# Gated cross-attention block: the attention tail by pairs of tiles

## The chip, the cores and the metric

The kernel runs on all 8 cores of one Trainium2 chip, one program per core, without communication. The metric is the device time of the slowest core in microseconds. A core has TensorE (PE, matmuls and transposes by matmul, results to the 8 banks of PSUM), VectorE (DVE), ScalarE (ACT), GpSimd (POOL, which does not reach PSUM) and SyncE (SP), which here issues all DMAs. Each engine works its own queue in order; semaphores order the engines among each other.

## The reference

Input x has 128 batches of 64 tokens of 128 numbers; the context has the same shape.

```python
x = x + tanh(g_xattn[0]) * xattn(layernorm(x), ctx, ctx, W_q, W_k, W_v, W_o, pos_q, pos_k, mask)
x = x + tanh(g_ffn[0]) * ffn(layernorm(x), gamma, beta, w_q, keys, key_in, key_out)

# xattn: 16 heads of 8
scores = Q @ K.T / sqrt(8) - slope[head] * (pos_q - pos_k), masked
e = exp(scores - max(scores))
attn = e / (1 + sum(e))
out = (attn @ V) @ W_o.T
# ffn: batch norm over ALL tokens, query projection, top-8 of two key sets, top-8 of their sums,
#      gelu(x . key_in[idx]) * softmax(scores), summed over key_out[idx]
```

Note the 1 in the denominator. The batch norm of the FFN needs the mean and variance over all 8192 tokens, so every core computes the attention of all of them, and the FFN only for its own 1024.

## The kernel before

The 8192 tokens are 64 tiles of 128 (two batches each); four tiles are a group, so there are 16 groups. The attention is a loop of 68 steps, written out by hand in the same way for each engine: `step(k)` lists what the engine does in step k for several tiles at once, each at another stage. With g, s = divmod(k, 4), s is the place of the step in its group.

TensorE in step k: the scores of tile k (`scores`, L893; a mask matmul per half that also opens the accumulation, then 16 matmuls into banks 3 and 4); the values of tile k - 2 (`values`, L922; 16 matmuls of probabilities by V with a column of ones appended, so that each head gives 8 numbers and the sum of its e, into bank 7); the output projection of tile k - 4 (`attn_wo`, L939, float32, into bank 7 at another place); the transposes of the probabilities of tile k - 1 (`probs_T`, L912, into banks 5 and 6); the transpose of the attention of tile k - 3 (`attn_turn`, L934, bank 0). Behind them comes one piece for the group two ahead: the query projection (s = 0, bank 1), the key projection (s = 1, bank 2), the values' projection (s = 2, bank 1), and at s = 3 the transposes of z of two groups back (`z_turn`, L883, bank 1; z is the normalised x after attention) and of x of three groups ahead (`x_turn`, L851, bank 2).

VectorE in step k: the row maximum of the scores (L1212) and the two subtractions (`shifted_scores`, L1184); the residual of tile k - 4 (`residual`, L1202); the division of tile k - 2 (`attended`, L1192: add one, reciprocal, product, each behind a semaphore of the one before); the layer norm's statistics of the new x of tile k - 4 (`x2_stats`, L1106) and of x of tile k + 16 (`x_stats`); at s = 3 z's statistics (`z_statistics`, L1144). Residual and statistics of a tile come in the same step.

ScalarE in step k first does one piece of projection work, then copies the transposed probabilities of tile k - 1 out of PSUM (L761, two halves), exponentiates tile k (L766, two halves), and copies the transposed attention of tile k - 3 (`attn_out`, L719). The projection work, with g, s = divmod(k - 1, 4): query (s = 0), key (s = 1), V in four pieces and the context's split into two float16 parts, `c_high` (s = 2), the copy of x's transposes, `x_out`, and of z (s = 3; z only for the core's own two groups).

GpSimd in one iteration per group: finishes layer norm statistics (`ln_variance`, which waits for `stat1_ok` and `stat2_ok` of VectorE, and `ln_root`), normalises z of two groups back, takes the low parts of q and k of the group two ahead, normalises x of three ahead, makes the mask term, and the low part of the context. The query and key parts then go through DRAM: SP stores them and loads them again in the layout that the score matmuls read, 13 loads per group, in the order of one list (L422 to L439), each behind its waits.

After step 67 TensorE multiplies the FFN's query weights with its keys (`ffn_keys`, L944), transposes the last group of z, and the batch norm follows from the statistics of all groups; then come the expert stages of the FFN.

A bank of PSUM that holds something for one engine is written again only after that engine has signalled: in `values` the waits are these.

```python
                pe.wait_ge(e_T_sb, 2 * i + 2)
                pe.wait_ge(v_sb, g + 1)
                wait(pe, attn_ok, i)
                wait(pe, x2_ok, min(i - 2, T - 4))
```

## Time and profile before

| | |
|---|---|
| median of 3 runs | 444.15 us (443.67 to 453.74) |
| profiled execution | 444.02 us, span of its slowest core 441.9 us |
| spans of the 8 cores | 433.5 to 441.9 us |
| first reduction of the attention (VectorE) | 35.1 us |
| last reduction | 290.7 us |
| last transposes of z begin | 309.1 us |
| busy | PE 350.3 us (79%), DVE 378.6 (86%), ACT 262.9 (59%), POOL 239.3 (54%) |
| chain that ended last, by engine | PE 38%, DVE 30%, ACT 17%, issue 10%, POOL 2%, DMA 2% |

The shares of the whole span are an average over three stages: the start until 40 us, the attention until 300 us, the FFN after it. Between 200 and 220 us, in the midst of the attention, PE is busy 19.26 us of 20, DVE 19.00, ACT 17.50 and POOL 15.90, at a granted clock of 1.00, which is TensorE's 2.4 GHz. "PE" counts matmuls, whose modelled ends overlap the next one; the distance between two starts says more than a busy share. In a timeline, equal neighbours are merged into one row with their count, and what stands in brackets is the idle time before a row and who ended it.

### The profile page before, as it was taken

To read this page: it belongs to the slowest core of one execution; us is meant where nothing else is said; L and a number is where in the kernel's file an instruction comes from. 1 tells how busy PE (TensorE), PEld (TensorE's weight loads), DVE (VectorE), ACT (ScalarE), POOL (GpSimd) and SP (SyncE) were. 2 spreads that over 40 slices of the span, in tenths; PEclk is the share of its full clock that TensorE was granted. 3 is DMA by queue.
4 is the path that set the end of the run, shared out by engine and by line. 5 is a ranking of instruction groups with operands and counts; after the bars stand their busy time and mean duration, and the time that the engine had idled before them with its cause. 6 is when DMAs were issued, how large, how long until landed. Compare 5 with 4: busy or idle time off the path is not lost.

```text
span 441.9 us, 15057 instructions; the slowest of 8 cores (433.5 to 441.9 us)
## 1 busy us (share of the span) xinstructions
PE 350.3 (79%) x5684; PEld 287.4 (65%) x5684; DVE 378.6 (86%) x1305; ACT 262.9 (59%) x561; POOL 239.3 (54%) x495
## 2 busy tenths in 40 slices
PE   0468999999999998999999988888694131749885
PEld 0225787787887786787787877778472031639875
DVE  5448899998999999899999989973599999999972
ACT  2147888987888887888988885550474111311110
POOL 5841758887788878778778735425113654100000
PEclk9999999998899999999999999996699565657669
DMA  6546743854754764753553435400000000000000
GB/s 166 134 126 184 197 147 73 203 139 95 180 128 86 182 151 86 180 145 104 138 130 97 115 110 118 165 3 1 1 1 1 1 1 1 1 4 1 15 15 25
DMA packets 54487, 40.33 MB, mean 91 GB/s; under 512 B 7440, under 2 KB 46352, under 8 KB 54416
## 3 DMA queue, kind: packets, MB, share of 16 engines
q1 hardware_dynamic: 54416, 39.38, 35.4%
q8 instruction: 46, 0.75, 0.8%
q14 instruction: 25, 0.20, 0.2%
HBM read 29.92 MB, written 9.18 MB: 88 GB/s over the span
## 4 chain that ended last, share of the span: by engine, by line
PE 38%; DVE 30%; ACT 17%; issue 10%; POOL 2%; DMA 2%; SPq 0%; ACTq 0%; DVEq 0%; POOLq 0%
PE PS L918 8%; PE PS L930 8%; ACT AR L766 5%; DVE A L1269 5%; PE PS L942 4%; PE PS L862 4%; DVE AR L1339 4%; ACT AR L709 4%; ACT AR L761 4%; DVE AR L1189 3%; DVE AR L1212 3%; PE PS L902 2%; PE PS L870 2%; DVE AR L1326 2%; PE PS L1077 2%
## 5 line engine op out<-in xcount | busy, mean ns | idle before, releaser
L761 ACT ACTIVATE AR<-PS 128x512 f32<-128x512 f32 x128 | 69.6, 595 | 42.8 <-PE PS L918 42.3
L1212 DVE TENSOR_REDUCE AR<-PS 128x16 f32<-128x1024 f32 x64 | 77.7, 1214 | 9.8 <-PE PS L908 9.7
L1189 DVE TENSOR_TENSOR AR<-PS,AR 128x512 f32<-128x512 f32 x128 | 82.5, 686 | 2.2
L930 PE MATMUL PS<-AR 128*64 128x18 f32 x2048 | 72.3, 213 | 13.9 <-ACT AR L761 6.6
L930 PEld LDWEIGHTS PS<-AR 128*64 128x64 f32 x2048 | 66.7, 139 | 18.9 <-ACT AR L761 11.3
L766 ACT ACTIVATE AR<-AR 128x512 f32<-128x512 f32 x128 | 73.6, 631 | 0.0
L918 PE MATMUL PS<-idf,AR 128*128 128x128 f32 x512 | 68.4, 278 | 0.7 <-issue 0.7
L918 PEld LDWEIGHTS PS<-idf,AR 128*128 128x128 f32 x512 | 59.6, 144 | 1.0 <-issue 0.8
L508 POOL TENSOR_SCALAR AR<-X,ln_mean,ln_rstd 128x128 f32<-128x128 f32 x114 | 49.9, 449 | 1.7
L1269 DVE TENSOR_TENSOR A<-AR,iota 128x4096 f16<-128x4096 f16 x16 | 36.9, 2309 | 0.0
L839 ACT ACTIVATE AR<-PS 128x512 f16<-128x512 f32 x16 | 9.4, 595 | 41.0 <-PE PS L1058 41.0
L942 PE MATMUL PS<-AR 128*128 128x128 f32 x128 | 31.9, 332 | 2.2 <-DVE X L1205 0.7
L908 PEld LDWEIGHTS PS<-AR 64*128 64x128 f16 x1024 | 27.9, 113 | 6.9 <-issue 0.5
L535 POOL TENSOR_SCALAR AR<-AR 128x512 bf16<-128x512 int32 x16 | 31.2, 1953 | 1.4
L491 POOL TENSOR_TENSOR ln_pow<-ln_var,minus_half 128x8 f32<-128x8 f32 (+1 forms) x19 | 27.9, 1467 | 1.5
L908 PE MATMUL PS<-AR 64*128 64x64 f16 x1024 | 28.6, 195 | 0.0
L902 PE MATMUL PS<-idb,AR 64*128 64x512 bf16 x128 | 26.9, 398 | 1.7 <-DMA AR<-q_d 1.3
L1058 PEld LDWEIGHTS PS<-AR,A 64*128 64x128 f16 x1024 | 18.6, 114 | 14.8 <-DVE A L1269 12.4
L1058 PE MATMUL PS<-AR,A 64*128 64x16 f16 x1024 | 19.8, 176 | 10.3 <-DVE AR L1378 9.2
L1027 PE MATMUL PS<-idh,planes 128*128 128x128 f16 x80 | 8.1, 295 | 24.4 <-POOL planes L636 13.3
L870 PE MATMUL PS<-A 128*128 128x512 f16 x48 | 14.5, 416 | 15.0 <-DVE A L1161 12.0
L529 POOL TENSOR_TENSOR A<-AR,A 128x512 f16<-128x512 f32 x13 | 15.1, 1164 | 19.7 <-ACT AR L683 19.7
(132 smaller groups left out, 748.9 us busy)
## 6 DMA issues: line engine op xcount, KB each, us to landing
AR<-k_d SPq DMA_DIRECT2D x96, 64.0 KB, 3.1
AR<-q_d SPq DMA_DIRECT2D x96, 64.0 KB, 4.2
X<-in_x SPq DMA_DIRECT2D x8, 512.0 KB, 9.2
AR<-in_ctx_T SPq DMA_DIRECT2D x16, 256.0 KB, 5.6
AR<-in_mask_T SPq DMA_DIRECT2D x8, 512.0 KB, 6.8
k_d<-AR SPq DMA_DIRECT2D x16, 256.0 KB, 2.9
q_d<-AR SPq DMA_DIRECT2D x16, 256.0 KB, 3.6
AR<-kpos_d SPq DMA_DIRECT2D x16, 128.0 KB, 5.2
```

The costliest lines, as they stand in the source:

```text
L508: pool.tensor_scalar(dst[:, t, :], X[:, G4 * g + t, :], ln_mean[:, n % 2, i:i + 1], ln_rstd[:, n % 2, i:i + 1], ALU.add, ALU.mult).then_in ...
L761: act.activation(e_sb[:, 512 * n:512 * n + 512], PS[:, 5 + n, :], ACT.Copy).then_inc(e_T_sb, 1)
L766: act.activation(e[:, 512 * n:512 * n + 512], e[:, 512 * n:512 * n + 512], ACT.Exp, scale=1.0 / SCORE).then_inc(probs, 1)
L902: pe.matmul(PS[:, 3 + n, :].rearrange("p (h k) -> p h k", k=S), mb[par][r, t], idb[r, r].unsqueeze(1).broadcast_to([64, HG, S]), start=Tru ...
L908: last = pe.matmul(PS[:, 3 + n, S * h:S * h + S], Qp[par][r, h].rearrange("p c s t -> p (c s) t")[:, :, t], Kp[par][r, h, t], start=False, ...
L918: last = pe.transpose(PS[:, 5 + n, c * P:c * P + P], E[i % 2][:, 2 * p:2 * p + 2, :].rearrange("p h k -> p (h k)"), idf)
L930: last = pe.matmul(PS[64 * c:64 * c + 64, 7, 18 * p:18 * p + 18], ET[i % 2][:, p, 64 * c:64 * c + 64], Vt[g % VBUFS][:, t, c, p], start=Tr ...
L942: pe.matmul(wo_place(i), aT, WoT, start=True, stop=True).then_inc(wo_ok, 1)
L1058: last = pe.matmul(PS[:, 2 * (n % RING) + a, 2 * LO * t:2 * LO * t + 2 * LO], A[r, n % A_SLOTS, u, :, k], Bm[p % 2].rearrange("p u c l k - ...
L1189: dve.tensor_tensor(E[i % 2][:, hs, :], PS[:, 3 + n, :].rearrange("p (h k) -> p h k", k=S), rows(smax[:, hs], S), ALU.subtract).then_inc(s ...
L1212: dve.tensor_reduce(smax, PS[:, 3:5, :].rearrange("p b (h k) -> p (b h) k", k=S), AX.X, ALU.max).then_inc(max_ok, 1)
L1269: dve.tensor_tensor(A[:, n % A_SLOTS], of_unit(hi16[:, p], gi).unsqueeze(2).broadcast_to(shape), iota.unsqueeze(1).broadcast_to(shape), AL ...
```

## The change

The tail of the attention, from the values to the residual, goes by pairs of tiles. Pair pr holds tiles 2 pr and 2 pr + 1 and has one bank, 7 or 0 in turn: first the values of both (columns 0 to 287), then, in their place, the two transposes (0 to 255), and the output projection of both (256 to 511).

- The denominator's one is added by TensorE: a matmul of the identity with a row pattern of eight zeros and a one opens the accumulation of a pair, and the values add to it. VectorE's addition is gone, and a reciprocal of 32 replaces two of 16.
- The output projection takes the attention and W_o as two float16 parts each, three products for each tile. ScalarE's copy out of PSUM gives the high part, a new VectorE instruction (`attn_low`, between the reduction and the subtractions of odd steps) the low part. The projection of a pair is issued in step 2 pr + 5, behind the probabilities' transposes.
- The values of an even tile wait for the residual of the pair before the last (`x2_ok`), which VectorE does at the end of the odd step before. The wait for `attn_ok` is gone.
- VectorE does the division and the residual in odd steps. The statistics of the new x and of x come in even steps, two at a time; those of tiles 58 to 61 in step 65, of 62 and 63 in step 67.
- z is turned in a group's first step, for the group three back, between the values and the transposes of attention, into bank 2, behind the copy of x out of the same bank; its statistics move to the first step too. The turn of group 14 comes in step 67.
- ScalarE splits the context one step later, in the step of `x_out` and ahead of it.
- The mask's factor -1e30 moves from GpSimd's mask term into the identity that TensorE multiplies it with.

```diff
-        def wo_place(i):
-
-            return PS[:, 7, 2 * P:3 * P] if i < T - 4 else PS[:, 4, 0:P]
+        def tail_bank(pr):
+
+            return (7, 0)[pr % 2]
+
+        def wo_place(pr):
+
+            return PS[:, tail_bank(pr), 2 * P:4 * P]
...
-            for m in (idf, idb, idh):
-                pool.affine_select(out=m, in_=m, compare_op=ALU.not_equal, fill=1.0, base=0,
+            for m, fill in ((idf, 1.0), (masked, MASKED), (idh, 1.0)):
+                pool.affine_select(out=m, in_=m, compare_op=ALU.not_equal, fill=fill, base=0,
                                    pattern=[[-1, P]], channel_multiplier=1).then_inc(ids, 1)
 
+            pool.memset(one_more[:, 0:HD], 0.0).then_inc(ids, 1)
+            pool.memset(one_more[:, HD:HD + 1], 1.0).then_inc(ids, 1)
...
-                pool.tensor_scalar(mb[g % 2], maskI[:, n % MASK_SLOTS, at:at + G4], 0.0, MASKED, ALU.is_equal,
-                                   ALU.mult).then_inc(mask_ok, 1)
+                pool.tensor_scalar(mb[g % 2], maskI[:, n % MASK_SLOTS, at:at + G4], 0.0, None, ALU.is_equal).then_inc(mask_ok, 1)
...
-            def attn_out(i):
-                wait(act, attn_T, i + 1)
-                wait(act, wo_ok, i)
-                act.activation(aT, PS[:, 0, 0:P], ACT.Copy).then_inc(attn_T_sb, 1)
+                    act.activation(ZT[:, GT * g:GT * g + GT], PS[:, 2, :], ACT.Copy).then_inc(z_sb, 1)
+
+            def attn_out(pr):
+                wait(act, attn_T, pr + 1)
+                wait(act, wo_ok, pr)
+                act.activation(aP[:, 0], PS[:, tail_bank(pr), 0:2 * P], ACT.Copy, scale=ATTN_SCALE).then_inc(attn_hi, 1)
...
                     if s == 2 and g + 2 < NG:
                         v_out(g + 2)
-                    if s == 2 and g + 3 < NG:
+                    if s == 3 and g + 3 < NG:
                         c_high(g + 3)
-                    if s == 3 and g + 3 < NG:
                         x_out(g + 3)
-                    if s == 3 and g >= 2:
-                        z_out(g - 2)
+                    if s == 0 and g >= 3:
+                        z_out(g - 3)
...
-                if 3 <= k < T + 3:
-                    attn_out(k - 3)
+                if 4 <= k < T + 3 and k % 2 == 0:
+                    attn_out(k // 2 - 2)
...
-                wait(pe, attn_ok, i)
-                wait(pe, x2_ok, min(i - 2, T - 4))
+                if i % 2 == 0:
+                    wait(pe, x2_ok, i // 2 - 1)
+                    pe.matmul(PS[:, tail_bank(i // 2), 0:2 * (HD + 1) * H].rearrange("p (n e) -> p n e", e=HD + 1), idh,
+                              one_more.unsqueeze(1).broadcast_to([P, 2 * H, HD + 1]), start=True, stop=False, skip_group_check=True)
+                at = (HD + 1) * H * (i % 2)
                 for p in range(HP):
                     for c in range(2):
-                        last = pe.matmul(PS[64 * c:64 * c + 64, 7, 18 * p:18 * p + 18], ET[i % 2][:, p, 64 * c:64 * c + 64],
-                                         Vt[g % VBUFS][:, t, c, p], start=True, stop=True)
+                        last = pe.matmul(PS[64 * c:64 * c + 64, tail_bank(i // 2), at + 18 * p:at + 18 * p + 18],
+                                         ET[i % 2][:, p, 64 * c:64 * c + 64], Vt[g % VBUFS][:, t, c, p], start=False, stop=True,
+                                         skip_group_check=True)
                 last.then_inc(av_ok, 1)
 
-            def attn_turn(i):
-                pe.wait_ge(attn_ok, i + 1)
-                wait(pe, attn_T_sb, i)
-                pe.transpose(PS[:, 0, 0:P], attn[:, i % 2].rearrange("p h d -> p (h d)"), idf).then_inc(attn_T, 1)
-
-            def attn_wo(i):
-                pe.wait_ge(attn_T_sb, i + 1)
-                wait(pe, x2_ok, i)
-                pe.matmul(wo_place(i), aT, WoT, start=True, stop=True).then_inc(wo_ok, 1)
+            def attn_turn(pr):
+                pe.wait_ge(attn_ok, pr + 1)
+                for j in range(2):
+                    last = pe.transpose(PS[:, tail_bank(pr), P * j:P * j + P], attn[:, j].rearrange("p h d -> p (h d)"), idf)
+                last.then_inc(attn_T, 1)
+
+            def attn_wo(pr):
+                if pr == 0:
+                    pe.wait_ge(wkv_ok, 3)
+                pe.wait_ge(attn_lo, pr + 1)
+                for j in range(2):
+                    for of_a, of_w in PRODUCTS:
+                        last = pe.matmul(wo_place(pr)[:, P * j:P * j + P], aP[:, of_a, P * j:P * j + P], WoP[:, of_w],
+                                         start=(of_a, of_w) == PRODUCTS[0], stop=(of_a, of_w) == PRODUCTS[-1])
+                last.then_inc(wo_ok, 1)
...
-                if 4 <= k:
-                    attn_wo(k - 4)
+                if s == 0 and g >= 3:
+                    wait(pe, x_T_sb, min(NG, g + 3))
+                    z_turn(g - 3)
+                if 4 <= k < T + 3 and k % 2 == 0:
+                    attn_turn(k // 2 - 2)
                 if 1 <= k < T + 1:
                     probs_T(k - 1)
-                if 3 <= k < T + 3:
-                    attn_turn(k - 3)
+                if 5 <= k and k % 2 == 1:
+                    attn_wo((k - 5) // 2)
                 if s == 0 and g + 2 < NG:
+                    wait(pe, v_sb, g + 2)
+                    project_q(g + 2)
+                if s == 1 and g + 2 < NG:
                     wait(pe, z_stat, g - 2)
                     wait(pe, z_sb, min(OG, g - 2))
-                    project_q(g + 2)
-                if s == 1 and g + 2 < NG:
                     project_k(g + 2)
                 if s == 2 and g + 2 < NG:
                     pe.wait_ge(q_hi, g + 3)
                     project_v(g + 2)
-                if s == 3 and g >= 2:
-                    wait(pe, v_sb, min(NG, g + 3))
-                    wait(pe, z_stat, g - 2)
-                    z_turn(g - 2)
+                if k == T + 3:
+                    z_turn(NG - 2, 1)
...
+            weight_parts(WoP, WoT)
             dve.wait_ge(gates_ok, 1)
+            ch.link(dve.tensor_scalar(gates[:, 2:3], gates[:, 2:3], 1.0 / (ATTN_SCALE * CTX_W_SCALE), None, ALU.mult))
...
-            def attended(i):
-                dve.wait_ge(av_ok, i + 1)
-                o = PS[:, 7, 0:144].rearrange("p (h e) -> p h e", e=HD + 1)
-                dve.tensor_scalar(den, o[:, :, HD], 1.0, None, ALU.add).then_inc(den_ok, 1)
-                dve.wait_ge(den_ok, 2 * i + 1)
-                dve.reciprocal(den, den).then_inc(den_ok, 1)
-                dve.wait_ge(den_ok, 2 * i + 2)
-                wait(dve, attn_T, i - 1)
-                dve.tensor_tensor(attn[:, i % 2], o[:, :, 0:HD], rows(den, HD), ALU.mult).then_inc(attn_ok, 1)
-
-            def residual(i):
-                dve.wait_ge(wo_ok, i + 1)
-                xi = X[:, i:i + 1, :]
-                dve.scalar_tensor_tensor(xi, wo_place(i).unsqueeze(1), gates[:, 2:3], xi, ALU.mult,
+            def attended(pr):
+                dve.wait_ge(av_ok, 2 * pr + 2)
+                o = PS[:, tail_bank(pr), 0:2 * (HD + 1) * H].rearrange("p (t h e) -> p t h e", t=2, e=HD + 1)
+                dve.reciprocal(den, o[:, :, :, HD]).then_inc(den_ok, 1)
+                dve.wait_ge(den_ok, pr + 1)
+                wait(dve, attn_T, pr)
+                dve.tensor_tensor(attn, o[:, :, :, 0:HD], rows(den, HD), ALU.mult).then_inc(attn_ok, 1)
+
+            def attn_low(pr):
+                dve.wait_ge(attn_hi, pr + 1)
+                dve.scalar_tensor_tensor(aP[:, 1], PS[:, tail_bank(pr), 0:2 * P], ATTN_SCALE, aP[:, 0], ALU.mult,
+                                         ALU.subtract).then_inc(attn_lo, 1)
+
+            def residual(pr):
+                dve.wait_ge(wo_ok, pr + 1)
+                xi = X[:, 2 * pr:2 * pr + 2, :]
+                dve.scalar_tensor_tensor(xi, wo_place(pr).rearrange("p (t d) -> p t d", t=2), gates[:, 2:3], xi, ALU.mult,
                                          ALU.add).then_inc(x2_ok, 1)
 
             def step(k):
@@ -1211,30 +1235,39 @@
                     dve.wait_ge(scores_ok, k + 1)
                     dve.tensor_reduce(smax, PS[:, 3:5, :].rearrange("p b (h k) -> p (b h) k", k=S), AX.X,
                                       ALU.max).then_inc(max_ok, 1)
+                if k % 2 == 1 and 5 <= k:
+                    attn_low(k // 2 - 2)
                 if k < T:
                     shifted_scores(k)
                 if k == 0:
                     c_low(2)
-                if 4 <= k < T:
-                    residual(k - 4)
-                if 2 <= k < T + 2:
-                    attended(k - 2)
-                if k >= T:
-                    residual(k - 4)
+                if k % 2 == 1 and 3 <= k < T + 2:
+                    attended(k // 2 - 1)
+                if s == 0 and g >= 3:
+                    z_statistics(g - 3)
+                if k % 2 == 1 and 5 <= k:
+                    residual(k // 2 - 2)
                 if s == 0:
                     wait(dve, var_ok, min(g + 1, NG + 1))
-                if 4 <= k:
-                    x2_stats(k - 4)
-                for i in ((k,), (k,), (k, k + 1), ())[s]:
-                    if i + 2 * XPIECE < T:
+                if k % 2 == 0 and 6 <= k < T:
+                    for i in (k - 6, k - 5):
+                        x2_stats(i)
+                if k == T + 1:
+                    for i in range(T - 6, T - 2):
+                        x2_stats(i)
+                if k == T + 3:
+                    for i in range(T - 2, T):
+                        x2_stats(i)
+                if k % 2 == 0 and k + 2 * XPIECE < T:
+                    for i in (k, k + 1):
                         x_stats(i + 2 * XPIECE)
-                if s == 3 and g >= 2:
-                    z_statistics(g - 2)
+                if k == T + 3:
+                    z_statistics(NG - 2, 1)
```

## Rows read from the trace of the kernel before

**Rows 1.** Timeline of VectorE, one group of tiles (start, duration, ..., [idle before]).
```profile
199.54 1.21 DVE L1212 TENSOR_REDUCE AR<-PS 128x16 f32<-128x1024 f32 x1
200.78 1.29 DVE L1189 TENSOR_TENSOR AR<-PS,AR 128x512 f32<-128x512 f32 x2
201.99 0.34 DVE L1205 SCALAR_TENSOR_TENSOR X<-PS,gates,X 128x128 f32<-128x128 f32 x1
...
202.73 0.29 DVE L1200 TENSOR_TENSOR attn<-PS,AR 128x128 f32<-128x128 f32 x1
...
203.66 1.23 DVE L1212 TENSOR_REDUCE AR<-PS 128x16 f32<-128x1024 f32 x1 [0.25 <-PE PS L908]
...
215.66 1.21 DVE L1212 TENSOR_REDUCE AR<-PS 128x16 f32<-128x1024 f32 x1
```

**Rows 2.** Timeline of TensorE in the same group, same columns.
```profile
202.01 1.02 PE L862 MATMUL PS<-AR 128*128 128x512 f32 x2
202.97 0.39 PE L902 MATMUL PS<-idb,AR 64*128 64x512 bf16 x2
...
203.55 1.11 PE L930 MATMUL PS<-AR 128*64 128x18 f32 x32
...
204.92 1.04 PE L918 MATMUL PS<-idf,AR 128*128 128x128 f32 x8
205.79 0.27 PE L937 MATMUL PS<-idf,attn 128*128 128x128 f32 x1
205.90 0.81 PE L870 MATMUL PS<-A 128*128 128x512 f16 x3
```

**Rows 3.** Timeline of ScalarE in the same group, same columns.
```profile
205.62 1.08 ACT L761 ACTIVATE AR<-PS 128x512 f32<-128x512 f32 x2 [0.63 <-PE PS L918]
206.59 1.15 ACT L766 ACTIVATE AR<-AR 128x512 f32<-128x512 f32 x2
207.63 0.28 ACT L722 ACTIVATE AR<-PS 128x128 f32<-128x128 f32 x1
...
211.65 1.61 ACT L709 ACTIVATE AR<-PS 64x256 f32<-64x256 f32 x4
213.29 0.63 ACT L682 ACTIVATE A<-AR 128x512 f16<-128x512 f32 x1
...
214.47 1.08 ACT L761 ACTIVATE AR<-PS 128x512 f32<-128x512 f32 x2
...
216.63 0.61 ACT L676 ACTIVATE AR<-PS 128x512 f32<-128x512 f32 x1
```

**Rows 4.** Instructions by line and form, VectorE (| busy us, mean ns of one).
```profile
L1384 DVE SCALAR_TENSOR_TENSOR AR<-PS,gates,X 128x256 f32<-128x256 f32 x4 | 1.9, 480 | 4.0 <-PE PS L1077 4.0
...
L1371 DVE RECIPROCAL AR<-AR 128x32 f32<-128x32 f32 x1 | 0.4, 353 | 0.0
```

**Rows 5.** Timeline of GpSimd at the end of attention.
```profile
294.55 0.20 POOL L474 TENSOR_TENSOR ln_mean<-ln_in 128x4 f32<-128x4 f32 x1 [9.33 <-DVE ln_in L1110]
...
298.47 1.74 POOL L508 TENSOR_SCALAR AR<-X,ln_mean,ln_rstd 128x128 f32<-128x128 f32 x4
```

**Rows 6.** Timeline of TensorE at the end of attention.
```profile
301.57 1.06 PE L890 MATMUL PS<-idf,AR 128*128 128x128 f32 x4
...
309.11 1.09 PE L890 MATMUL PS<-idf,AR 128*128 128x128 f32 x4
```

**Rows 7.** Timeline of VectorE at the end of attention.
```profile
290.72 1.21 DVE L1212 TENSOR_REDUCE AR<-PS 128x16 f32<-128x1024 f32 x1
```

**Rows 8.** Timeline of GpSimd, the group of rows 1.
```profile
199.54 0.22 POOL L474 TENSOR_TENSOR ln_mean<-ln_in 128x8 f32<-128x8 f32 x1
...
210.11 0.88 POOL L508 TENSOR_SCALAR AR<-X,ln_mean,ln_rstd 128x128 f32<-128x128 f32 x2
```

**Rows 9.** Timeline of SP's DMA issues, the group of rows 1.
```profile
202.29 3.82 SPq L381 DMA_DIRECT2D AR<-q_d  x6
```

**Rows 10.** DMA issues of the page (count, KB each, us to landing).
```profile
AR<-q_d SPq DMA_DIRECT2D x96, 64.0 KB, 4.2
```

More of the change, by code:

```diff
@@ L56 @@
 CTX_W_SCALE = 2.0 ** 6
+ATTN_SCALE = 2.0 ** 4
 K_SCALE = QK_SCALE / (CTX_SCALE * CTX_W_SCALE)
@@ L130, in gated_block @@
         idf = sb("idf", [P, P])
-        idb = sb("idb", [P, P], BF16)
+        masked = sb("masked", [P, P], BF16)
         idh = sb("idh", [P, P], F16)
@@ L150, in gated_block @@
         ln_b = sb("ln_b", [P, 2 * G4])
+        one_more = sb("one_more", [P, HD + 1], F16)
         minus_half = sb("minus_half", [P, 1])
@@ L203, in gated_block @@
         smax = carve([P, H])
-        den = carve([P, H])
-        aT = carve([P, P])
+        den = carve([P, 2, H])
+        aP = carve([P, 2, 2 * P], F16)
         A32 = A.rearrange("p s u v t -> p (s u v t)").bitcast(F32)
@@ L219, in gated_block @@
         WvP = zcarve([P, 2, D], F16)
+        WoP = zcarve([P, 2, D], F16)
         carve, at = carver(AR, WORDS)
@@ L268, in gated_block @@
         e_T, e_T_sb, av_ok, den_ok, attn_ok = (sem(n) for n in ("e_T", "e_T_sb", "av_ok", "den_ok", "attn_ok"))
-        attn_T, attn_T_sb, wo_ok, x2_ok = (sem(n) for n in ("attn_T", "attn_T_sb", "wo_ok", "x2_ok"))
+        attn_T, attn_hi, attn_lo, wo_ok, x2_ok = (sem(n) for n in ("attn_T", "attn_hi", "attn_lo", "wo_ok", "x2_ok"))
         z_T, z_sb, z_stat, bn_ok = (sem(n) for n in ("z_T", "z_sb", "z_stat", "bn_ok"))
@@ L848, in _ @@
         def _(pe):
-            pe.wait_ge(ids, 6)
+            pe.wait_ge(ids, 9)
             def x_turn(g, bank=2):
@@ L881, in project_v, with z_turn @@
                 last.then_inc(v_ps, 1)
-            def z_turn(g, bank=1):
+            def z_turn(g, bank=2):
                 if g < NG - 1:
@@ L902, in scores @@
                     pe.matmul(PS[:, 3 + n, :].rearrange("p (h k) -> p h k", k=S), mb[par][r, t],
-                              idb[r, r].unsqueeze(1).broadcast_to([64, HG, S]), start=True, stop=False, skip_group_check=True)
+                              masked[r, r].unsqueeze(1).broadcast_to([64, HG, S]), start=True, stop=False, skip_group_check=True)
                 for h in range(HG):
@@ L1003, in _ @@
             ffn_keys()
-            z_turn(NG - 1, 2)
+            z_turn(NG - 1)
             def expert_in(m):
@@ L1106, in x2_stats @@
             def x2_stats(i):
-                dve.wait_ge(x2_ok, i + 1)
+                dve.wait_ge(x2_ok, i // 2 + 1)
                 n, slot = z_stats_at(i // G4)
@@ L1142, in k_low, with z_statistics @@
                 last.then_inc(k_sb, 1)
-            def z_statistics(g, bank=1):
+            def z_statistics(g, bank=2):
                 dve.wait_ge(z_T, g + 1)
@@ L1236, in _ @@
             last_normalise()
-            z_statistics(NG - 1, 2)
+            z_statistics(NG - 1)
             dve.wait_ge(z_stat, NG)
```

5 lines of the change are left out of this document (2 added, 3 removed).

## The prediction

> **What bounds the kernel now.** I read the busy shares of the engines first, then the timeline of each engine over one undisturbed group of four tiles, where the reader is to look at gaps and at what ended them. A group takes 16.12 us, from the reduction at 199.54 to the one at 215.66, and VectorE waits in it once, 0.25 us for the scores [rows 1]. TensorE follows closely behind [rows 2], and ScalarE has the most slack: it waits 0.63 us per step for the transposed probabilities [rows 3]. So VectorE is the bound, and TensorE is a few tenths of a microsecond from being it. Durations below are from start to start where rows allow it; an instruction's busy time is some 0.08 us longer, since the next one starts inside it (two subtractions are 1.29 busy, 1.20 from start to start [rows 1]).
>
> **What the change saves on VectorE.** Per pair go two additions of one, two small reciprocals, two products and two residuals; in come one reciprocal of 32, one product of 256, one residual of 256 and a new low part of 256. The reciprocal of 32 took 0.35, the residual form on 256 columns 0.48 [rows 4]; the product is 0.29 for 128 columns [rows 1] plus 128 more columns, 0.42. From start to start: reciprocal 0.38 (its reader waits for it), product 0.34, residual 0.40, low part 0.37 (bounds 0.30 and 0.45: its form doesn't occur before with these operands). The odd step, which now holds the whole tail, is reduction 1.13, low part 0.37, subtractions 1.20, reciprocal 0.38, product 0.34, residual 0.40: 3.82. The even step is 1.24 + 1.20 + four statistics at 0.20, or 3.24, and 0.60 more with z statistics. A group is then 14.7 us of VectorE's work, over 1 us less than now. TensorE's six half-width products replace four passes (about 0.4 for 0.66 per pair) and the ones matmul adds 0.14 (0.1 to 0.25).
>
> The rows give the reciprocal 0.35 us for 32 elements, and it reads SBUF there. The Trainium skill, "VectorE: DVE Perf Modes", section on the TRN2 errata, states 120 cycles plus one per element for a PSUM source, which for 32 elements is an estimate of 0.16 us. By the Trainium skill's figure the group below would be 16.86 and the total 2 us less. I take the row, since it is the same operation and size.
>
> **What the change adds: two new waits, on TensorE.** First, the values of an even tile wait for the residual of the pair that last used the bank. That residual is the last VectorE instruction of the preceding odd step, where until now the values waited only for the product of the tile before. Second, the z turn stands in a group's first step, between the values and the transposes of attention and probabilities, in bank 2. It waits for ScalarE's copy of x, which comes in the same step behind the exponentials of the step before and, newly, behind the split of the context. Queued behind it on TensorE are the probabilities' transposes, for which ScalarE's next copies wait, the query projection, and the next scores, for which VectorE waits.
>
> This closes a loop of one group, which I add up from the z turn to the next one:
> - z turn 4 transposes at 0.11, attention 2 more (0.22), probabilities 0.87, query projection 0.96, scores until the next reduction 0.69 [rows 2]: 3.18.
> - That reduction (odd step) until the residual is signalled: 1.13 + 0.37 + 1.20 + 0.38 + 0.34 + 0.48, and 0.14 until TensorE moves: 4.04.
> - Even tile: ones 0.14, values 1.04, attention's transposes 0.22: 1.40.
> - Transposes of the probabilities until ScalarE's first copy 0.70, then two copies 0.97, exponentials 1.04, copy of a pair 0.26 (0.28 busy for one tile now), the four pieces of V 1.64, copies 0.97, exponentials 1.04, context split 1.18, copy of x 0.61 and 0.03 to TensorE [rows 2, 3]: 8.44. ScalarE waits nowhere in this stretch: shifted scores and transposes are ready earlier.
>
> Sum 17.06, against 16.12: +0.94 per group, for the 11 groups 3 to 13, which have both a z turn and a copy of x: **+10.3 us**. VectorE then idles about 2 us per group: its saving is lost.
>
> **The end of attention.** The statistics of tiles 58 and 59 now come at step 65, those of 59 until now at step 63; GpSimd cannot normalise group 14 before, TensorE cannot turn it, and the FFN keys and the last turn stand behind that turn in its queue. From the last reduction: residual out and values of 62 at 4.05; ones and values 1.18, z turn 0.44, attention 0.22, then 0.70 to ScalarE: 6.6; the second half's copy is out at 7.7; values of 63 1.1; reciprocal, product, residual 1.11; two statistics 0.48: 10.4. GpSimd needs 3.92 from there to the first normalised tile and 1.74 for four [rows 5], and starts 0.15 late: 16.2. The turn of group 14 and the keys take 7.54, from 301.57 to 309.11 [rows 6]: the last turn starts at 23.8. Now it starts 309.11 - 290.72 = 18.4 after the last reduction [rows 6, 7]. **+5.4 us**, and all that follows is in series with it.
>
> **The rest.** In the start, weight parts and a gate factor put three small instructions before VectorE's first reduction: +0.5. Groups 1 and 2 have no z turn and so no stall: by the same sums 15.7, together -1. In the last two groups no projections are left; VectorE's old work of 15.0 per group falls to some 14.4, and 10.8 to 10.5 in the last three steps: -1. GpSimd: the statistics that it waits for come about 4 us later in a group. Its chain from there to the last normalised x takes 210.99 - 199.54 = 11.45 with a wait of 1.08 in it [rows 8], so x is ready 14.4 to 15.5 after the group's first reduction, and the turn of x is issued at 17.06 - 0.69 - 0.44 = 15.9: hidden, barely; without that cover up to 1 us per group. SP: the low parts of q and k are out 2 to 4 us later, and so are 13 operand loads, which SP issues in order. Today the last issue ends at 206.1 [rows 9], lands 4.2 later [rows 10], and the scores want it about 215: 4 to 5 us of cover, 1 to 2 after. The mask term loses one of two operations, on GpSimd's slack: 0.
>
> Sum: 10.3 + 5.4 + 0.5 - 1 - 1 = +14.2. The profiled execution is 444.02 us (span 441.9), 0.1 below the median of the runs shown, so its sum needs no shift: **458 us**. Its own range is 452 to 463: 0.3 us per group for the estimated pieces, 1 us at the end.
>
> **Rivals.**
> 1. ScalarE keeps up and the z turn does not wait. The first wait alone then gives 4.04 + 1.40 + 0.87 + 0.74 + 0.69 = 7.74 for steps 1 and 2 and 8.40 (z turn, query projection) for steps 3 and 0: 16.14, as now. With the end and the rest: 444 + 5.4 - 1.5 = 448. For it: ScalarE's slack today. Against: the waits that make this slack sit behind the same TensorE transposes that the even step delays, and V's copies and the split follow without a pause.
> 2. Faster: VectorE stays the bound, and the group follows its work, 14.7 plus today's gap of 0.3: 15.0, or -1.1 over 13 groups, and 444 + 5.4 - 14 = 435 to 437. Its place is the even step: it decides if the values can start before the residual is out and the copy of x is out 2 us earlier than I add up. For it: VectorE waits only 0.25 us in today's group. Against: the loop has no VectorE idle time to give back; it is over 2 us too long.
> 3. The operand loads or the turn of x lose their cover, and each group waits another 0.5 to 1 us: 464 to 470. For it: 1 us of cover is little. Against: the group that grows gives some back.
>
> **How the numbers follow.** Forecast 0.56, rival 1 0.21, rival 2 0.13, rival 3 0.10. The range 441 to 463 leaves out rival 3, most of rival 2 and little else. Two per cent, about what a measurement of this kernel tells from no change, is 8.9 us, so slower begins at 453.0 and faster ends at 435.3. Slower: nearly all of the forecast and rival 3, 0.61. Faster: half of rival 2, 0.07. Within: 0.32.
>
> **What would show it.** In groups 3 to 13 a gap of 0.7 to 0.9 us on TensorE ahead of the z turn, released by ScalarE's copy of x; one of 0.3 to 0.5 ahead of the values of even tiles, released by the residual; VectorE waiting 1 us or more for the scores of a group's second step; reductions 17 us apart every fourth. At the end, 3 us or more of TensorE waiting for GpSimd ahead of the turn of group 14, and the last turn 23 to 24 us after the last reduction. The forecast is wrong if reductions stand 16.2 us apart or less, or if the z turn starts without a wait.

## The result, and the profile after

The changed kernel takes **465.64 us** (463.69 to 466.14, 4 runs) against 444.40 for the kernel before in the same comparison: 1.0475 times as long, 95% interval 1.0433 to 1.0518. It is slower by 21.2 us, where 14.2 were forecast. Some executions of a kernel fall into a slower state, so below a time is the median of all its executions, while a ratio (with its 95% interval) compares undisturbed ones alone. The profiled execution took 466.14 us, the span of its slowest core (core 3) is 464.3.

The stages, as means over the eight cores of the two profiled executions:

| stage | before, us | after, us | difference | forecast |
|---|---|---|---|---|
| until the first reduction | 34.1 | 35.1 | +0.9 | +0.5 |
| groups 0 to 13 | 227.3 | 237.7 | +10.3 | +9.3 |
| groups 14 and 15, to the last reduction | 25.8 | 28.2 | +2.4 | -1 |
| last reduction to the last turn of z | 17.5 | 24.6 | +7.0 | +5.4 |
| the rest (batch norm, FFN) | 133.2 | 134.7 | +1.4 | 0 |

They add up to the +22.1 by which the mean span grew (438.0 to 460.2). The first row can't be told from chance: the eight cores of one execution differ in it by 3.4 us before and 4.5 after.

From the page of the kernel after, parts 1 and 5 (busy us and share; then busy, mean ns, idle before and its releaser):

```profile
PE 358.2 (77%) x5780; PEld 290.5 (63%) x5780; DVE 366.8 (79%) x1180; ACT 260.1 (56%) x529; POOL 231.8 (50%) x497
...
L1236 DVE TENSOR_REDUCE AR<-PS 128x16 f32<-128x1024 f32 x64 | 78.0, 1219 | 37.0 <-PE PS L915 36.9
```

VectorE's work did fall, from 378.6 us to 366.8, but its reductions now wait 36.9 us for scores, where before they waited 9.7 us. What TensorE waits for in the whole span (us in total, times, longest), the three rows of its waits that belong to the change:

```profile
PE PS L935 <- DVE X L1229: 14.9, 28, 1.7
...
PE PS L897 <- ACT AR L684: 6.6, 11, 0.6
...
PE PS L897 <- POOL AR L517: 4.3, 1, 4.3
```

L935 is the matmul of ones ahead of an even tile's values, which waits for the residual (L1229); L897 is the z turn, which waits for ScalarE's copy of x (L684), in 11 groups, and once at the end for GpSimd's normalisation (L517). TensorE's timeline around the first step of a steady group (start, duration, what, in brackets the idle time before):

```profile
206.16 0.30 PE L935 MATMUL PS<-one_more,idh 128*128 128x288 f16 x1 [0.56 <-DVE X L1229]
206.38 1.11 PE L940 MATMUL PS<-AR 128*64 128x18 f32 x32
208.14 0.66 PE L897 MATMUL PS<-idf,AR 128*128 128x128 f32 x4 [0.64 <-ACT AR L684]
```

ScalarE's timeline just there shows no gap; the two halves of the context split (L690, L691) stand ahead of the copy of x:

```profile
206.45 0.63 ACT L690 ACTIVATE A<-AR 128x512 f16<-128x512 f32 x1
206.97 0.63 ACT L691 ACTIVATE AR<-AR 128x512 f32<-128x512 f32 x1
207.49 0.59 ACT L684 ACTIVATE AR<-PS 128x512 f32<-128x512 f32 x1
209.54 1.09 ACT L768 ACTIVATE AR<-PS 128x512 f32<-128x512 f32 x2 [1.46 <-PE PS L925]
```

And VectorE pays in the step after, where before it waited once per group for 0.25 us [rows 1]:

```profile
205.19 0.42 DVE L1219 TENSOR_TENSOR attn<-PS,AR 128x256 f32<-128x256 f32 x1
205.54 0.47 DVE L1229 SCALAR_TENSOR_TENSOR X<-PS,gates,X 128x256 f32<-128x256 f32 x1
...
211.37 1.23 DVE L1236 TENSOR_REDUCE AR<-PS 128x16 f32<-128x1024 f32 x1 [1.07 <-PE PS L915]
```

Every fourth reduction comes 17.11 us later: the median of groups 8 to 13 on all cores, with 17.06 forecast. Further on in TensorE's timeline stand the even tile's values, the transposes behind them, and the next group's z turn:

```profile
215.38 0.30 PE L935 MATMUL PS<-one_more,idh 128*128 128x288 f16 x1 [0.42 <-DVE X L1229]
...
216.92 1.04 PE L925 MATMUL PS<-idf,AR 128*128 128x128 f32 x8
...
225.24 0.66 PE L897 MATMUL PS<-idf,AR 128*128 128x128 f32 x4 [0.64 <-ACT AR L684]
```

The end of attention on core 3, TensorE (the last reduction starts at 303.30):

```profile
316.38 0.82 PE L957 MATMUL PS<-A,AR 128*128 128x128 f16 x6 [1.06 <-DVE AR L1223]
321.47 1.11 PE L897 MATMUL PS<-idf,AR 128*128 128x128 f32 x4 [4.27 <-POOL AR L517]
322.38 6.87 PE L967 MATMUL PS<-A 128*128 128x32 f32 x32
329.06 1.09 PE L897 MATMUL PS<-idf,AR 128*128 128x128 f32 x4
```

and GpSimd, idle for 15.75 us until the statistics of tiles 58 to 61 come:

```profile
315.76 0.20 POOL L483 TENSOR_TENSOR ln_mean<-ln_in 128x4 f32<-128x4 f32 x1 [15.75 <-DVE ln_in L1129]
...
319.68 1.74 POOL L517 TENSOR_SCALAR AR<-X,ln_mean,ln_rstd 128x128 f32<-128x128 f32 x4
```

### The profile page after: what moved, and what is told of

Same layout as the page of the kernel before. It is cut to its first block, busy times and chain, and to the rows that moved or that the text cites. A ratio compares the mean times of both kernels' runs of the same rounds, so it can differ in the third digit from the quotient of the medians.

```text
span 464.3 us, 14856 instructions; the slowest of 8 cores (455.6 to 464.3 us)
## 1 busy us (share of the span) xinstructions
PE 358.2 (77%) x5780; PEld 290.5 (63%) x5780; DVE 366.8 (79%) x1180; ACT 260.1 (56%) x529; POOL 231.8 (50%) x497
## 4 chain that ended last, share of the span: by engine, by line
PE 32%; DVE 32%; ACT 19%; issue 9%; DMA 3%; POOL 3%; SPq 1%; ACTq 0%; DVEq 0%; POOLq 0%
ACT AR L773 6%; PE PS L925 6%; DVE AR L1210 6%; PE PS L940 5%; ACT AR L768 4%; DVE A L1302 4%; DVE AR L1372 4%; PE PS L1096 3%; PE PS L869 3%; ACT AR L717 3%; PE PS L897 3%; DVE AR L1236 2%; DVE AR L1359 2%; PE PS L948 2%; DVE attn L1219 2%
## 5 line engine op out<-in xcount | busy, mean ns | idle before, releaser
L1236 DVE TENSOR_REDUCE AR<-PS 128x16 f32<-128x1024 f32 x64 | 78.0, 1219 | 37.0 <-PE PS L915 36.9
L925 PE MATMUL PS<-idf,AR 128*128 128x128 f32 x512 | 70.9, 283 | 0.0
L940 PEld LDWEIGHTS PS<-AR 128*64 128x64 f32 x2048 | 65.1, 138 | 8.7 <-issue 4.8
L517 POOL TENSOR_SCALAR AR<-X,ln_mean,ln_rstd 128x128 f32<-128x128 f32 x114 | 49.9, 449 | 1.7
L1302 DVE TENSOR_TENSOR A<-AR,iota 128x4096 f16<-128x4096 f16 x16 | 36.9, 2308 | 0.0
L909 PE MATMUL PS<-masked,AR 64*128 64x512 bf16 x128 | 28.1, 393 | 8.9 <-DMA AR<-q_d 6.1
L915 PE MATMUL PS<-AR 64*128 64x64 f16 x1024 | 29.6, 195 | 0.0
L483 POOL TENSOR_TENSOR ln_mean<-ln_in 128x8 f32<-128x8 f32 (+1 forms) x19 | 4.1, 215 | 50.7 <-DVE ln_in L1129 42.6
L909 PEld LDWEIGHTS PS<-masked,AR 64*128 64x128 bf16 x128 | 7.4, 93 | 33.7 <-issue 22.9
L1077 PEld LDWEIGHTS PS<-AR,A 64*128 64x128 f16 x1024 | 18.6, 114 | 14.6 <-DVE A L1302 12.9
L1046 PE MATMUL PS<-idh,planes 128*128 128x128 f16 x80 | 8.7, 309 | 23.8 <-POOL planes L644 13.3
L717 ACT ACTIVATE AR<-PS 64x256 f32<-64x256 f32 x64 | 25.3, 396 | 0.6
```

What stands on the lines that cost most here:

```text
L517: pool.tensor_scalar(dst[:, t, :], X[:, G4 * g + t, :], ln_mean[:, n % 2, i:i + 1], ln_rstd[:, n % 2, i:i + 1], ALU.add, ALU.mult).then_in ...
L717: last = act.activation(Vt[g % VBUFS][64 * h2:64 * h2 + 64, :, c, :, (HD + 1) * h2:(HD + 1) * h2 + HD], src[:, :, :, h2, :], ACT.Copy, sca ...
L909: pe.matmul(PS[:, 3 + n, :].rearrange("p (h k) -> p h k", k=S), mb[par][r, t], masked[r, r].unsqueeze(1).broadcast_to([64, HG, S]), start= ...
L915: last = pe.matmul(PS[:, 3 + n, S * h:S * h + S], Qp[par][r, h].rearrange("p c s t -> p (c s) t")[:, :, t], Kp[par][r, h, t], start=False, ...
L925: last = pe.transpose(PS[:, 5 + n, c * P:c * P + P], E[i % 2][:, 2 * p:2 * p + 2, :].rearrange("p h k -> p (h k)"), idf)
L940: last = pe.matmul(PS[64 * c:64 * c + 64, tail_bank(i // 2), at + 18 * p:at + 18 * p + 18], ET[i % 2][:, p, 64 * c:64 * c + 64], Vt[g % VB ...
```

## The experiments

Theory A is the prediction's: a loop of one group through the z turn and ScalarE, a shorter one through the residual, and late statistics at the end. Twelve kernels were run; "group" is the median of groups 8 to 13 over the eight cores, and ratios are to the kernel before in the same comparison.

**1. Copy of x ahead of the context split** (ScalarE, s = 3).

```diff
-                        c_high(g + 3)
                         x_out(g + 3)
+                        c_high(g + 3)
```

> The change with two of ScalarE's instructions exchanged: in the step in which it copies x, that copy now goes ahead of the split of the context instead of behind it. Theory A (two loops): the z turn waits for ScalarE's copy of x at the end of a loop of one group, 17.06 us; the split's 1.18 us leave that loop, which falls to 15.88, below the other loop (values of an even tile wait for the residual), which I add up to 16.14. So groups 3 to 13 fall from 17.11 to 16.1 to 16.3, the wait ahead of the z turn is gone or under 0.1 us, and the time is 465.6 - 10 = 455 to 457. Rival B (TensorE itself is the bound, through six products per pair and the matmul of ones): the group stays at 17.1, the idle time moves to another instruction, 465. Rival C (the lower TensorE clock in single steps is what costs): under 3 us.

Measured: 460.7 us, 1.034 (1.026 to 1.042); the group is 16.40. TensorE on core 6:

```profile
206.61 0.30 PE L935 MATMUL PS<-one_more,idh 128*128 128x288 f16 x1 [0.38 <-DVE X L1229]
206.84 1.11 PE L940 MATMUL PS<-AR 128*64 128x18 f32 x32
207.88 0.66 PE L897 MATMUL PS<-idf,AR 128*128 128x128 f32 x4
```

The wait ahead of the z turn is gone, the one for the residual is left and sets the group: 16.40 where I had added up 16.14. Rival B (TensorE the bound) falls, and so does rival C, which had under 3 us. The time fell by 5 us and not by 10: 0.7 per group instead of 0.95, in fewer groups (3 still takes 17.1 and 5 takes 18.0), and five cores have one group of 17.7 to 19.2 besides.

**2. z turn back in the fourth step, bank 1**, with its copy and statistics.

```diff
-                if s == 0 and g >= 3:
-                    wait(pe, x_T_sb, min(NG, g + 3))
-                    z_turn(g - 3)
...
+                if s == 3 and g >= 2:
+                    wait(pe, v_sb, min(NG, g + 3))
+                    wait(pe, z_stat, g - 2)
+                    z_turn(g - 2, 1)
```

> The change with the z turn put back where it stood before: last in a group's fourth step, in bank 1, with its copy and its statistics; all else as in the change. Theory A: the loop through the z turn is gone; what stays is the loop through the residual, 4.04 + 1.40 + 0.87 + 0.96 + 0.69 for the pair with the query projection and 7.74 for the other, 15.7 per group, and a copy of x that the query projection now waits for, 15.5. Groups 3 to 13 take 15.7 to 16.1, the time is 451 to 455. If the z turn's place is not what costs (rival B), 464 to 466. In neither case the end of attention changes by more than 1 us.

Measured: 453.33 us, 1.021 (1.015 to 1.027), group 15.97. This one edit gives back 12 of the 21 us. TensorE on core 4, the first steps of both pairs of a group:

```profile
213.19 0.30 PE L935 MATMUL PS<-one_more,idh 128*128 128x288 f16 x1
...
221.26 0.30 PE L935 MATMUL PS<-one_more,idh 128*128 128x288 f16 x1 [0.42 <-DVE X L1227]
```

The z turn now stands at the end of the step ahead of the first of these rows, which shows no wait: it fills the time in which TensorE waited for the residual there.

**3. Residual ahead of the next pair's reciprocal and product** (VectorE, odd steps).

```diff
+                if k % 2 == 1 and 5 <= k:
+                    residual(k // 2 - 2)
                 if k % 2 == 1 and 3 <= k < T + 2:
                     attended(k // 2 - 1)
...
-                if k % 2 == 1 and 5 <= k:
-                    residual(k // 2 - 2)
```

> The change with VectorE's residual of the odd step ahead of the reciprocal and the product of the next pair instead of behind them. Theory A: both loops pass through the residual and lose 0.38 + 0.34 = 0.72 us; the z turn's loop gives groups of 16.34 instead of 17.06, the last two groups, which have the residual's loop alone, lose 0.72 per pair (15.53 to some 14.3 for four steps, 11.42 to some 10.5 for three). Time 465.6 - 8.5 - 2 = 455. Rival D (the z turn's wait is set by ScalarE's own work and not by the even step's delay): the wait for the residual shrinks, the wait ahead of the z turn grows by as much, the group stays at 17.1, and only the last two groups gain: 463.

Measured: 456.76 us, 1.027 (1.020 to 1.035). Groups lie between 16.25 and 16.7, some at 18; group 14 takes 14.48 (15.53 in the change), the last three steps 10.66 (11.42). Rival D falls: the residual lies on the z turn's loop as well. The group lost some 0.5 us rather than the 0.72 added up; on core 5 the wait ahead of the z turn grew from 0.64 to 0.88, so a part of rival D's reasoning holds.

**4. Statistics of tiles 58 and 59 two steps earlier.**

```diff
+                if k == T - 1:
+                    for i in range(T - 6, T - 4):
+                        x2_stats(i)
                 if k == T + 1:
-                    for i in range(T - 6, T - 2):
+                    for i in range(T - 4, T - 2):
```

> The change with the statistics of tiles 58 and 59 at the end of VectorE's step 63 (right behind their residual) instead of step 65. Theory A (end of attention): GpSimd normalises group 14 some 6 us earlier, its turn stands at its place in TensorE's queue without a wait, 12.6 us after the last reduction instead of 16.8; the last turn then comes 19 to 20.5 after it instead of 24.4, and the time falls by 4 to 5.5 us to 460 to 462. Rival E (the last group's own normalisation is as late and holds the last turn): under 1.5 us.

Measured: 459.38 us, 1.034 (1.027 to 1.041): 6 us less than the change. Core 4, last reduction at 296.07:

```profile
309.49 0.82 PE L957 MATMUL PS<-A,AR 128*128 128x128 f16 x6 [0.94 <-DVE AR L1223]
310.10 1.06 PE L897 MATMUL PS<-idf,AR 128*128 128x128 f32 x4
310.96 6.88 PE L967 MATMUL PS<-A 128*128 128x32 f32 x32
317.64 1.09 PE L897 MATMUL PS<-idf,AR 128*128 128x128 f32 x4
```

The turn of group 14 no longer waits, and rival E falls. On four cores the last turn comes 19.4 after the last reduction, as expected. On core 4 and three others it comes 21.1 to 21.9 after it: on core 4, values and transposes ahead of it took nearly twice as long (1.90 instead of 1.11 for the values of a tile, in the same timeline). In the mean the last turn is 4.1 us sooner (20.5 after the last reduction, 24.6 in the change); the rest of the 6 us lies in stages that this edit leaves alone.

**5. Both 1 and 3.**

> The change with both of the single edits: ScalarE's copy of x ahead of the context split, and VectorE's residual ahead of the next pair's reciprocal and product. Alone they gave groups of 16.40 (the loop through the residual, then the longest) and of 16.26 to 16.65 (the loop through the z turn). Theory A: together the z loop has 17.06 - 1.18 - 0.72 = 15.2, the residual's loop 16.40 - 2 times 0.72 = 15.0; VectorE's work is 14.7 and TensorE, with an even step of 3.9 and an odd one of 3.8, gives 15.4. So groups of 15.3 to 15.7, and some 449 us: the two gains add to more than either. If the two waits were one cost counted twice, the group stays at 16.3 and the time at 456.

Measured: 452.71 us, 1.014 (1.008 to 1.020). In time the gains nearly add, 4.9 and 8.9 alone and 12.9 together. But the group is 16.27, not 15.3 to 15.7, and 16.3 is what the other reading, one cost counted twice, had given; run 10 decides between them. TensorE's first mask matmul of a group waits 0.8 us for "issue", that is for something the profile does not name. GpSimd's timeline on core 4 names it, beside TensorE's:

```profile
217.06 1.51 POOL L544 TENSOR_SCALAR AR<-AR 128x512 bf16<-128x512 int32 x1
...
218.68 0.39 PE L909 MATMUL PS<-masked,AR 64*128 64x512 bf16 x2 [0.82 <-issue]
```

L544 is the mask term, the last link of GpSimd's chain: it ends at 218.57, and the scores start 0.11 later. This is a third loop (theory F): statistics to mask term 11.8, then scores, reduction, subtractions and the next statistics 4.5: 16.3. The prediction had put the mask term at nothing, "on GpSimd's slack"; for the change itself, whose group is longer, that holds (run 11), and it fails as soon as the group is to be under 16.3.

**6. The denominator's one on VectorE again.**

```diff
-                    pe.matmul(PS[:, tail_bank(i // 2), 0:2 * (HD + 1) * H]..., idh, one_more..., start=True, stop=False)
...
+                dve.tensor_scalar(den, o[:, :, :, HD], 1.0, None, ALU.add).then_inc(den_ok, 1)
```

> The change with the one of the denominator added on VectorE again: no matmul of ones on TensorE, and ahead of each pair's reciprocal an addition on 32 elements. Theory A: the even tile's values start after the residual as before, so TensorE's chain loses 0.23 us in an even step, VectorE's odd step gains 0.3 to 0.4, and both lie on the loop: the group becomes 17.1 to 17.3, the time 466 to 468. If the matmul of ones were what makes TensorE late (rival B), the group falls by 0.3 or more: 460 to 462.

Measured: 467.32 us (1.048, 1.042 to 1.055), group 17.11. Where the loop through the z turn sets the period, this part of the change is worth nothing either way; in a kernel with another bound it was not tried.

**7. Edits 2, 3 and 4 together.**

> The change with three edits: z turn back in the fourth step (alone: groups of 15.97, 453.3 us), residual ahead of the reciprocal and product, statistics of tiles 58 and 59 in step 63 (alone: the last turn 2.8 us sooner, 459.4 us). Theory A: in the run with the z turn back, the values waited for the residual in one step of four, 0.42 us, which goes; then TensorE's order of work gives 15.4 to 15.6. 453.3 - 11 times 0.42 - 0.8 in the last two groups - 4.8 at the end = 443, about the kernel before; VectorE is the bound in the last two groups only. If the saving on VectorE were lost for another reason than these waits, the group stays at 15.9 and the time at 447 or above.

Measured: 442.09 us, **0.992** (0.989 to 0.996): 0.8% less than the kernel before, with an interval that leaves out 1. The group is 15.72, a little over the 15.4 to 15.6 expected; GpSimd's loop without z's statistics in it, 11.8 + 3.9, adds up to as much, and runs 9 and 12 test that.

**8. As 7, with the FFN keys spread over steps 57 to 63.**

> As the kernel with three edits, and the 16 FFN key products spread over steps 57, 59, 61 and 63 (into bank 2, which is free by then; the last turn goes to bank 3) instead of between the last two z turns. Theory A: the keys take 7.1 us between the last two turns, at the lower TensorE clock; without them the last turn waits for GpSimd's normalisation of group 15, some 18 us after the last reduction instead of 21.6. The steps that take the keys grow by 0.15 each. 443 - 3.6 + 0.6 = 440, below the kernel before. If the last group's statistics and normalisation are later than I think, the last turn waits for them and nothing is gained: 443.

Measured: 459.63 us, 17.5 more than 7. Two rows of TensorE's timeline on core 4:

```profile
270.56 2.35 PE L972 MATMUL PS<-A 128*128 128x32 f32 x10 [10.35 <-DMA A<-in_keys_T]
...
314.10 1.11 PE L897 MATMUL PS<-idf,AR 128*128 128x128 f32 x4 [5.31 <-POOL AR L517]
```

The forecast left out when the keys are loaded: SP issues that load behind the last operands (at 263.27 on this core, landing 7.2 later), and TensorE stood 10.35 us in step 57 with everything behind it; group 14 took 28 to 33 us. And the last turn waited for GpSimd instead of the keys, 17.65 us after the last reduction on this core, where in run 7 it came 18.4 to 19.3 after it: under 2 us are to be had there.

**9. As 7, with the mask term one group ahead** (theory F).

```diff
-                if g + 1 < NG:
-                    mask_term(g + 1)
+                if g + 2 < NG:
+                    mask_term(g + 2)
```

> The kernel with three edits (z turn back, residual first, statistics of 58 and 59 earlier: groups of 15.72, 442.1 us) and a fourth: at the place where GpSimd computed the mask term of the next group it now computes that of the group after it, so no score waits for it. Theory F (a third loop, through GpSimd): statistics of x to the mask term 11.8 us, then scores, reduction, subtractions and the next statistics 3.9: 15.7, the group measured. Without the mask term in it the loop is 14.2; TensorE's waits of 0.19 and 0.27 us per group go, and groups fall to 15.2 to 15.4, TensorE's order of work being next. Time 442.1 - 11 times 0.4 = 437 to 438.5. If GpSimd isn't the bound, 442 as before.

Measured: 456.74 us, 1.023 (1.017 to 1.029). GpSimd's waits between 70 and 270 us on core 4:

```profile
POOL AR L544 <- DMA AR<-in_mask_T: 27.0, 6, 6.7
```

Moved one group up, the mask term meets the load of the mask, which until then had landed well ahead of it: six waits of 3 to 7 us, with x's next normalisation behind them. The shortest groups are 15.42.

**10. As 5, with the mask term one group ahead.**

> The kernel with x copied first and the residual first (groups of 16.27 where I had added up 15.3 to 15.7) and GpSimd's mask term one group ahead. Theory F: the loop through GpSimd is 11.8 + 4.5 (with the z statistics ahead of those of x) = 16.3, which is the group measured; without the mask term it is 14.8, and the group falls to 15.3 to 15.6, as added up before: 444 to 446. If the two waits were counted twice, or another engine is the bound, the group stays at 16.27 and the time at 452.

Measured: 462.74 us (459.58 to 467.12). The same: groups without a wait for a load are 15.60 (from 16.27, and at the upper end of the 15.3 to 15.6 expected), those with one up to 21.6. So the 16.27 of run 5 was GpSimd's loop, and not one cost counted twice.

**11. The change with the mask term one group ahead, alone.**

> The change with the mask term one group ahead and nothing else. Theory F with A: in the change the loop through the z turn (17.1) is longer than the one through GpSimd (16.3), so the group stays at 17.1 and the time at 465 within 1 us. If GpSimd holds the change itself, the group falls by 0.3 us or more: 462 or less.

Measured: 471.44 us, 1.064 (1.059 to 1.068). Groups 11 to 13 stay at 17.11, as A says. Of groups 3 to 8 the odd ones are longer on most cores, up to 19.1, by the waits for the loads, which the forecast had left out. But the even ones behind them are shorter, 16.1 to 17.0, and groups 0 to 13 together take 236.8 (237.7 in the change). The profiled execution took 466.14 us, as the change did; why the other three took 470 to 473, the traces don't show.

**12. As 9, with the mask's loads issued two groups earlier.**

```diff
+            load_mask(1)
             for g in range(NG):
...
-                    load_mask(g // 2 + 1)
+                    if g // 2 + 2 < T // XPIECE:
+                        load_mask(g // 2 + 2)
```

> The kernel with four edits (z turn back, residual first, earlier statistics of tiles 58 and 59, mask term one group ahead), in which the mask term waited six times 3 to 7 us for the load of the mask, and the mask's loads issued two groups earlier. Theory F: without that wait all of groups 3 to 13 are as short as those without a load were, 15.42, against 15.72 with three edits: 442.1 - 11 times 0.3 = 439, below the kernel before (444.5). If the loads, moved, collide with those of the operands or with the start, single groups stay long and it is 442 or more.

Measured: **438.69 us, 0.987 (0.981 to 0.992)**, the fastest of all, as expected (439). The group is 15.42 on all cores, and GpSimd's mask term no longer waits for a load on any of them. VectorE's timeline on core 5, and TensorE's at the same place:

```profile
207.35 1.22 DVE L1237 TENSOR_REDUCE AR<-PS 128x16 f32<-128x1024 f32 x1 [0.32 <-PE PS L918]
...
206.66 0.39 PE L912 MATMUL PS<-masked,AR 64*128 64x512 bf16 x2
206.89 0.42 PE L918 MATMUL PS<-AR 64*128 64x64 f16 x16
207.24 1.11 PE L943 MATMUL PS<-AR 128*64 128x18 f32 x32
```

VectorE still waits 0.3 us for scores twice per group; on none of the eight cores does TensorE wait anywhere in groups 8 to 13. TensorE is the bound now, which is why only 0.7 us per group of VectorE's saving of over 1 us arrive.

## Why the prediction was right in its main loop and short in its sum

- **The loop through the z turn: right.** 17.06 added up, 17.11 measured, with both waits at the places named (0.64 ahead of the z turn, a little under the 0.7 to 0.9 forecast; 0.42 and 0.56 ahead of even values) and VectorE's 1.07 in the second step. The four legs agree as well, so the sum is no accident: 3.23, 4.01, 1.54 and 8.32 us in the rows above, for 3.18, 4.04, 1.40 and 8.44. Runs 1, 2 and 3 each shortened this loop or took out a link, and the group fell each time. Groups 0 to 13 together came out at +10.3 against +9.3: groups 3 to 13 +11.3 for +10.3 (steps at a lower clock, below, are in it), groups 1 and 2 -1.9 for -1 (they took 15.85 and 15.97), group 0 +1.0 where no change was forecast.
- **"In the last two groups ... -1": wrong in its bound; this step failed by most.** It took VectorE's work, 14.4 and 10.5, as the bound there. Measured 15.53 and 11.42 on undisturbed cores, +1.2 against before, so the term was mis-sized by 2.2. The bound was the loop through the residual, which needs no projections. By rival 1's terms without the projection in them (7.74 less 0.74) it is 7.00 a pair, and 14.4 per group with one z turn, no more than VectorE's work. It measured 7.54 (from 276.72 to 284.26 on core 2, an odd step's reduction to the next):

```profile
276.72 1.22 DVE L1236 TENSOR_REDUCE AR<-PS 128x16 f32<-128x1024 f32 x1 [0.35 <-PE PS L915]
278.17 0.42 DVE L1223 SCALAR_TENSOR_TENSOR AR<-PS,AR 128x256 f16<-128x256 f32 x1 [0.23 <-ACT AR L730]
...
281.05 0.30 PE L935 MATMUL PS<-one_more,idh 128*128 128x288 f16 x1 [0.56 <-DVE X L1229]
...
284.26 1.22 DVE L1236 TENSOR_REDUCE AR<-PS 128x16 f32<-128x1024 f32 x1 [0.51 <-PE PS L915]
```

Here VectorE's low part waits 0.23 us for ScalarE's copy of the pair (L730), a link that the sum did not have; the ones, values and transposes make up most of the rest. Run 3, which takes 0.72 a pair out of this loop, gives 14.48 and 10.66, about the 14.4 and 10.5 forecast. The other 1.2 of the stage's +2.4 lies on five cores with a granted clock below 1.00 (last section).
- **The end of attention: right in its cause, 1.6 short.** The last turn was forecast 23.8 after the last reduction; it came after 24.0 to 25.8, 24.6 in the mean. And the 18.4 from which it was counted was that of the slowest core [rows 6, 7]; the eight cores have 16.5 to 18.6, 17.5 in the mean. On two of them the keys ran in 3.7 us instead of 6.9, and the last turn waited for GpSimd. After the change the turn of group 14 and the keys took 7.6 us on all eight, behind a TensorE wait of 4.1 to 4.3 us. So +7.0, not +5.4. Run 4 shows the cause named, the statistics of tiles 58 and 59.
- **The rest at nothing: +1.4 measured.** From the last turn on, six cores of the kernel before took 132.8 to 133.1 us and two 134.0 and 134.6; after the change all took 134.1 to 135.6, and in run 12 133.2 to 134.6. The granted clock alone doesn't tell why: on core 4 it is 0.69 from 326 us on, on core 2 before 0.72 from 318 on, but on core 3 after 0.64. The cause stays open.
- **The rivals.** Rival 1 fell, as the z turn did wait; rival 3 too: neither the operand loads nor the turn of x were waited for in the steady groups. Rival 2 named the right place, the residual and the copy of x ahead of TensorE's even step, but not the next two loops behind it, through GpSimd (16.3) and through TensorE's order (15.42). That run 12 comes within 2 us of its 435 to 437 is partly luck: groups are 15.42 and not its 15.0, and the end, which it had at +5.4, is 1.3 later than before (18.8 after the last reduction in the mean).
- **The reciprocal.** From PSUM it takes as long as from SBUF in [rows 4]:

```profile
204.82 0.34 DVE L1216 RECIPROCAL AR<-PS 128x32 f32<-128x32 f32 x1
```

The row's 0.35 held. The prediction's estimate of 0.16 us was worked out from what the Trainium skill, "VectorE: DVE Perf Modes", section on the TRN2 errata, states for a PSUM source. The measurement decides against it, and the 2 us that hung on it did not come.

- **The chances.** The measured time lies 2.6 us above the top of the prediction's own range, 463. Its width went to the loop (0.3 us per group, off by 0.05) and the end (1 us, off by 1.6); the last two groups (off by 3.4 with the clock) and the rest (off by 1.4) had none.

## What to carry to other kernels

Where engines work through fixed orders, add up every closed loop through the queues, not the busiest engine: the longest one sets the period, and shortening it gives only the distance to the next (17.1, 16.4, 16.3, 15.7 and 15.4 here, through ScalarE, the residual, GpSimd twice and TensorE). A loop found for one stage is to be added up anew for every stage in which its links exist, with the waits that arise there. And before an instruction is moved ahead, look when its operands are loaded: the move of the keys lost 17.5 us (run 8) and that of the mask term some 14 (run 9) to loads that had landed in time for the old place; with the mask's loads moved too, the same move gained 3 us (run 12 against run 7).

## What the runs showed of the hardware

TensorE's clock falls in single steps, and not on all cores alike. In step 12, the first with a z turn, five of eight cores of the kernel after took 1.77 to 1.92 us for the probabilities' transposes instead of 1.04; core 3:

```profile
87.86 1.92 PE L925 MATMUL PS<-idf,AR 128*128 128x128 f32 x8
```

From 87.1 to 90.3 us the granted clock of core 3 is 0.50, the lower level of 1.2 GHz, and from 80 to 87 it was 1.00. That group took 18.78. The three other cores had the same two waits ahead of it (0.5 for the residual, 0.6 for the copy of x), stayed at 2.4 GHz (on core 0 a granted clock of 1.00 from 80 to 90 us) and took 17.11. Core 3 shows it again in step 60. The kernel before has such steps too: on core 0 the granted clock is 0.51 from 95.9 to 99.3 us, behind a wait of 1.81 us. So a slow step cost 1.7 us beside the waits ahead of it; that the new waits bring it on is likely and not shown, and what decides on which core, the runs don't tell.

Another fall lasts longer. On cores 0 and 1 of the kernel after, the granted clock is 0.81, between the two levels, from 232 to 285 us; groups 11 to 13 took 17.8 to 18.05 there, and the waits ahead of the z turn fell to 0.2. With both kinds, the last three steps took 11.42 to 15.21 us over the cores, and as the slowest core is the metric, it counts.
